# A data-dependent loop of layer steps: first two steps written out ahead of a shallower loop nest

## The diff under test

The helper `active_steps` was a context manager around one body. Now each engine's body is a function `step`, and the helper calls it three times in the program: once behind a first test of `code`, once behind a second test inside the first, and once inside two nested loops of 4 and 8 rounds with a test in each (2 + 4 x 8 steps are at least 33). What a step does is as it was, and the registers that count steps go on across the copies. The number of times that the step's instructions stand in each engine's program goes from one to three.

```diff
--- before.py
+++ after.py
@@ -5,7 +5,7 @@
 
 
 
-from contextlib import ExitStack, contextmanager
+from contextlib import ExitStack
 
 import concourse.bass as bass
 from concourse import mybir
@@ -29,7 +29,7 @@
 PS_ = SIDE + 2
 PADF = 904
 NB, NOPS, HID = 33, 19, 128
-STEPS = (3, 4, 3)
+STEPS = (4, 8)
 
 WARM = dict(inputs=6, means=4, deviations=4, choice=8, weights=8, exponentials=5, sums=2, copies=10)
 OPW = 1024
@@ -70,22 +70,26 @@
 DVE_UPTO = [g - a for g, a in enumerate(ACT_UPTO)]
 
 
-@contextmanager
-def active_steps(e, code):
-
-
-    assert STEPS[0] * STEPS[1] * STEPS[2] >= NB
-    with e.Fori(0, STEPS[0]):
-        with e.If(e.snap(code, min_val=0, max_val=4 * NB + 7) > 0):
-            with e.Fori(0, STEPS[1]):
-                with e.If(e.snap(code, min_val=0, max_val=4 * NB + 7) > 0):
-                    with e.Fori(0, STEPS[2]):
-                        c = e.snap(code, min_val=0, max_val=4 * NB + 7)
+def active_steps(e, code, step):
+
+
+    def taken():
+        return e.snap(code, min_val=0, max_val=4 * NB + 7)
+
+    assert 2 + STEPS[0] * STEPS[1] >= NB
+    with e.If(taken() > 0):
+        step(taken())
+        with e.If(taken() > 0):
+            step(taken())
+            with e.Fori(0, STEPS[0]):
+                with e.If(taken() > 0):
+                    with e.Fori(0, STEPS[1]):
+                        c = taken()
                         with e.If(c > 0):
-                            yield c
+                            step(c)
                         e.nop()
                 e.nop()
-        e.nop()
+
 
 
 def build(nc, x, par, con, ws1, wa1c, wa1r, ws2, wa2c, wa2r, amt, fmt, fwa, fwb, aw,
@@ -245,7 +249,8 @@
             sp.reg_mov(code, sp.snap(raw) & (OPW - 1))
             chosen = sp.alloc_register("sp_chosen")
             sp.reg_mov(chosen, 1)
-            with active_steps(sp, code) as c:
+            def step(c):
+
                 op = NOPS - (sp.snap(raw, min_val=0, max_val=(NOPS + 1) * OPW - 1) >> OPW.bit_length() - 1)
                 sp.reg_mov(which, (NB - (c >> 2)) * NOPS + op)
                 w = sp.snap(which, min_val=0, max_val=NB * NOPS - 1)
@@ -264,6 +269,8 @@
                 sp.reg_add(chosen, chosen, 1)
                 sp.load(raw, KINT[0:1, 0:1], bass_reorder=False)
                 sp.reg_mov(code, sp.snap(raw) & (OPW - 1))
+
+            active_steps(sp, code, step)
 
             sp.wait_ge(s["ln_out"], 8)
             for b in range(NIMG):
@@ -394,7 +401,8 @@
             a.reg_mov(na, 0); a.reg_mov(nf, 0)
             chosen = a.alloc_register("a_chosen")
             a.reg_mov(chosen, 1)
-            with active_steps(a, code) as c:
+            def step(c):
+
                 with a.If((c & 1) > 0):
                     k = a.snap(na, min_val=0, max_val=NB)
 
@@ -444,6 +452,8 @@
                 a.reg_add(chosen, chosen, 1)
                 a.load(code, KINT[0:1, 0:1], bass_reorder=False)
                 a.reg_mov(code, a.snap(code) & (OPW - 1))
+
+            active_steps(a, code, step)
 
             a.activation(WSM[:, 44:45], con_("eps6", 1), ACT.Sqrt)
             norm(2, "eps6")
@@ -763,7 +773,8 @@
             chosen = v.alloc_register("v_chosen")
             v.reg_mov(chosen, 1)
             v.reg_mov(na, 0); v.reg_mov(nf, 0)
-            with active_steps(v, code) as c:
+            def step(c):
+
                 past()
                 look_ahead()
                 with v.If((c & 1) > 0):
@@ -831,6 +842,8 @@
                 v.load(code, KINT[0:1, 0:1], bass_reorder=False)
                 v.reg_mov(code, v.snap(code) & (OPW - 1))
 
+            active_steps(v, code, step)
+
             norm(2, X, lambda h: half(XN, h))
 
             def hold(src, recip, low, high, tmp):
@@ -981,7 +994,8 @@
             t.reg_mov(na, 0); t.reg_mov(nf, 0)
             chosen = t.alloc_register("t_chosen")
             t.reg_mov(chosen, 1)
-            with active_steps(t, code) as c:
+            def step(c):
+
                 keep_warm(WARM["weights"])
                 with t.If((c & 1) > 0):
                     k = t.snap(na, min_val=0, max_val=NB)
@@ -1105,6 +1119,8 @@
                 t.load(code, KINT[0:1, 0:1], bass_reorder=False)
                 t.reg_mov(code, t.snap(code) & (OPW - 1))
 
+            active_steps(t, code, step)
+
             n = t.snap(chosen, min_val=1, max_val=NB + 1)
             t.wait_ge(s["x2_ready"], n)
             norm(2, X)
```

## The program it belongs to

```python
am[1:8, [0,1,2,10,11,12,13]] = fm[1:8, ...] = True      # attention and feed-forward
fm[0, :] = True                                         # block 0: feed-forward only
am[8, [14,15,8,9]] = fm[8, [14,15,8,9]] = True
fm[16:32, [3, 4]] = True
am[32, [10,11,12,13]] = True
fm[32, [5,6,7,2,4,10,11,12,13]] = True

def step(h, p):
    op = jnp.argmax(h[0, 0, :NOPS])
    q, k, v = h @ p['wq'][op], h @ p['wk'][op], h @ p['wv'][op]
    attn = softmax(einsum('bqd,bkd->bqk', q, k) * scale)
    y = einsum('bqk,bkd->bqd', attn, v) @ p['wo'][op]
    h = jnp.where(p['am'][op], y, h)
    z = relu(h @ p['w1'][op] + p['b1'][op]) @ p['w2'][op] + p['b2'][op]
    h = jnp.where(p['fm'][op], z, h)
    return h, None

x = x + conv_0(ln_c(x));  t = tokens(x)
t = t + scan(step, ln_t(t), blocks)      # the 33 blocks
x = image(t);  x = x + conv_1(ln_c(x));  t = tokens(x)
return image(t + spectral(ln_t(t)))
```

## The kernel as it stood

| | |
|---|---|
| median of 3 runs | 394.86 us (394.32 to 395.18) |
| the profiled execution | 392.9 us, its span 391.1 us |
| mean granted TensorE clock | 0.976 |
| busy share: TensorE matmul, VectorE, ScalarE | 89%, 60%, 42% |
| chain that ended last | PE 79%, DVE 11%, issue 6%, ACT 2% |
| first decision to the first operation behind the loop on TensorE | 153.1 to 253.7 us |
| instruction queues | q8: 42 packets, 0.69 MB; q14: 6 packets, 0.05 MB |

### Profiler output for the unedited kernel

The page is one execution under the profiler, slowest core; times in us unless marked ns, Lnnn a source line. Parts: engine busy times, 40 slices in busy tenths (PEclk is TensorE's granted clock), DMA queues, the critical chain, the costliest instruction groups (busy, mean ns, idle before and its releaser), DMA issues.

```text
span 391.1 us, 11384 instructions
## 1 busy us (share of the span) xinstructions
PE 348.5 (89%) x5049; PEld 201.0 (51%) x5049; DVE 232.9 (60%) x287; ACT 165.2 (42%) x158; POOL 18.9 (5%) x37
## 2 busy tenths in 40 slices
PE   8798999999999978797559998477799999999995
PEld 7434557743333337283123343353656677777884
DVE  2778999999999975456994794256412111111112
ACT  2851997878888812211007775212311111121111
POOL 4380000000000020000000000000000000000000
PEclk9899999999999999779999999989999999999999
DMA  5619000000000035000000000000040000000001
GB/s 160 206 22 328 5 2 2 2 2 3 2 2 2 2 139 195 11 18 2 0 2 0 2 2 0 2 0 2 19 106 3 3 3 3 3 3 3 3 3 43
DMA packets 10152, 12.79 MB, mean 33 GB/s; under 512 B 4086, under 2 KB 8952, under 8 KB 10104
## 3 DMA queue, kind: packets, MB, share of 16 engines
q1 hardware_dynamic: 9160, 8.85, 7.3%
q0 software_dynamic: 800, 3.00, 2.3%
q10 hardware_dynamic: 144, 0.20, 0.1%
HBM read 10.44 MB, written 0.40 MB: 28 GB/s over the span
## 4 chain that ended last, share of the span: by engine, by line
PE 79%; DVE 11%; issue 6%; ACT 2%; DMA 1%; DVEq 1%; SPq 0%; ACTq 0%
PE PS L875 79%; DVE TOPS L775 4%; DVE RSC L506 1%; DMA W1R<-in_fwa 1%; DVE TMP L695 0%; DVE pool_ L721 0%; DVE pool_ L544 0%; ACT SDC L325 0%; DVEq L776 0%; ACT pool_ L423 0%; DVE QZ L537 0%; DVE TMP L838 0%; DVE TMP L839 0%; ACT TMP L454 0%; DVE pool_ L823 0%
## 5 line engine op out<-in xcount | busy, mean ns | idle before, releaser
L875 PE MATMUL PS<-pool_,CON 128*32 128x392 f32 (+2 forms) x1320 | 111.6, 497 | 0.9 <-DVE pool_ L721 0.4
L382 ACT ACTIVATE pool_<-TMP,WA 128x3136 f32<-128x3136 f32 x27 | 78.1, 2926 | 12.3 <-PE PS L875 11.4
L721 DVE TENSOR_SCALAR pool_<-TMP,WA 128x3136 f32<-128x3136 f32 x45 | 81.1, 1848 | 0.8 <-PE PS L875 0.7
L875 PEld LDWEIGHTS PS<-pool_,CON 128*32 128x32 f32 (+1 forms) x1320 | 49.6, 111 | 60.9 <-issue 47.4
L864 DVE COPY pool_<-PS 128x392 f32<-128x392 f32 x32 | 18.1, 567 | 83.2 <-PE PS L875 83.2
L470 ACT ACTIVATE pool_<-PS 128x392 f32<-128x392 f32 x32 | 15.9, 498 | 85.0 <-PE PS L875 85.0
L875 PE MATMUL PS<-HE,WS 128*32 128x136 f32 (+3 forms) x1024 | 46.3, 333 | 0.8 <-DVE WS L859 0.8
L875 PE MATMUL PS<-pool_,WS 128*32 128x392 f32 (+3 forms) x1024 | 46.4, 333 | 0.0
L875 PEld LDWEIGHTS PS<-HE,WS 128*32 128x32 f32 x1024 | 32.3, 111 | 15.5 <-issue 9.6
L875 PEld LDWEIGHTS PS<-pool_,WS 128*32 128x32 f32 x1024 | 33.0, 110 | 13.9 <-issue 8.2
L875 PE MATMUL PS<-CON 128*128 128x196 f32 (+1 forms) x186 | 35.9, 342 | 1.1 <-DVE TOPS L775 0.8
(11 more groups left out here) (206 smaller groups left out, 277.6 us busy)
## 6 DMA issues: line engine op xcount, KB each, us to landing
pool_<-in_pho SPq DMA_DIRECT2D x1, 3144.0 KB, 10.4
HE<-in_phe SPq DMA_DIRECT2D x1, 3136.0 KB, 12.4
QZ<-CW SPq DMA_DIRECT2D x12, 98.0 KB, 2.2
CW<-in_cw POOLq DMA_DIRECT2D x2, 576.0 KB, 5.4
CON<-in_con POOLq DMA_DIRECT2D x1, 732.5 KB, 5.8
out_y<-Y SPq DMA_DIRECT2D x1, 392.0 KB, 2.4
CON<-in_con POOLq DMA_DIRECT2D x1, 337.0 KB, 3.6
CQ<-in_ws SPq DMA_DIRECT2D x16, 9.0 KB
```

The lines of the kernel that those rows point to most:

```text
L382: a.activation(RING[:, g % RG, :, :].rearrange("p b (r c) -> p b r c", r=SIDE), window(n // CQ), ACT.Abs, bias=WA2[:, n:n + 1], scale=-1.0 ...
L721: v.tensor_scalar(RING[:, g % RG, :, :].rearrange("p b (r c) -> p b r c", r=SIDE), window(n // CQ), WA2[:, n:n + 1], None, ALU.max).then_i ...
L875: return t.matmul(out_, lhsT, rhs, start=start, stop=stop, skip_group_check=True)
```

## Expected

The prediction took the way out of the loops, all on the chain, as the largest place. From 394.9 us it took 1.3 us there and 0.3 us at the first step, giving 393.3 us, between 390.8 and 396.6.

## Timing with the edit

New time over old: 1.0057, so slower.

The changed kernel took 397.08 us, median of 22 runs, beside 393.85 us for the kernel before in as many runs: a ratio of 1.0057, with a 95% interval from 1.0032 to 1.0081. It is slower. The medians are over all runs, while a ratio and its interval leave out the runs that lie more than 1.5% above the fastest of the same kernel. The profiled execution took 395.73 us, with a span of 393.8 us.

The account below looks back on a forecast made before the run.

Parts of the forecast that it names:

- 1.3 us saved on the way out of the loops: Behind the last decision: two failing tests fewer save 1.1 us on ScalarE, about 1.3 us on TensorE, all on the chain.
- 0.3 us on the way into the first step: Into the first step: SyncE passes one test instead of three before issuing W1R's transfer, which sets the start; 0.3 us saved.
- 0.53 us a failing test: ScalarE's way out: 3.15 us spent on six failing tests, one inner, three middle, two outer; 0.53 us each.
- the prediction's own scaling: Way out: ScalarE's 1.1 us saving becomes about 1.3 us on TensorE if its slower way scales alike.
- The rival that the prediction named: Way out: jumps over the never-run third copy cause one or two fetch stalls, about 396.5 us; slower by over 0.2%, chance 0.24.
- The row that it rested on: First step: TensorE stood for 1.70 us, nine matmuls behind its first jump over the attention part.
- The granted clock was expected as a bonus: Second norm: a shorter gap in front of it could keep the clock up and give a little more; no size given.
- The second step: near nothing: From first to second step: next to nothing gained, as TensorE is filled with its own 34 matmuls up to 175.08.

Follow-up runs that it names:

- all seven kernels: The kernel before, the changed kernel (1.0057) and five variants of TensorE's loops or third copy, at 1.0009, 1.0045, 0.9917, 0.9970 and 0.9929 of the kernel before.
- the first four experiments: Against the changed kernel: TensorE's old loops 1.0009, no third copy on TensorE 0.9917, one test over it 0.9970; against the kernel before: TensorE alone changed 1.0045.

## Afterwards

### Why the prediction was wrong

The prediction was 393.3 us, faster, from 1.3 us saved on the way out of the loops and 0.3 us on the way into the first step. The kernel came out 0.57% slower (ratio 1.0057, interval 1.0032 to 1.0081): 397.08 us against 393.85 us. "Way out" is here the time from VectorE's last decision, that no block is left, to TensorE's first matmul behind the loops.

**The step that failed: the sum for TensorE's way out held only the saved tests.** The prediction took 0.53 us a failing test from ScalarE, let TensorE save 1.3 us for two tests fewer, and put the jump over the third copy at nothing in the sum, leaving it to a rival. On ScalarE the saving came: its way out went from 4.55 to 3.17 us, 1.38 us less where 1.1 us was predicted. On TensorE the way out grew from 6.20 to 7.45 us. With the third copy taken out of TensorE's program and four failing rounds over one empty instruction left in, it was 3.94 us. So the rounds alone would have saved 2.26 us, more than predicted, and the missing term is 3.51 us for jumping over a copy of the step that never ran. The 1.3 us was also not what the prediction's own scaling gives: TensorE's 6.06 us to ScalarE's 4.41 us makes 1.5 us of 1.1 us. That changes nothing in the outcome.

**The main cause of the slowdown is the third copy in TensorE's program: on the way out TensorE jumps over it into instructions that have to be fetched first.** The copy alone is shown to cost the time: the changed kernel, without the copy on TensorE and with the four rounds kept, took 0.9929 of the time before (0.9893 to 0.9966), well apart from 1.0057 (1.0032 to 1.0081). By the two ratios that is about 5 us (an estimate), of which 3.51 us stand on the way out; where the rest arises was not located. One test over the third copy, in no loop, gave a way out 2.70 us longer than no copy at all, the test included. With TensorE alone put back to the old loops the way out was 6.17 us and the time 1.0009 of that before; with TensorE alone changed they were 7.17 us and 1.0045. These two ratios are less firm by themselves, as their intervals reach the neighbouring result.

That it is a fetch rests on the instruction packets. Two of 16 KB came on the way out in the changed kernel, one with a single test over the copy, and none in the four kernels where TensorE jumps over no unused copy. With the single test the packet started 2.6 us before TensorE's first matmul, and in the first step of all seven kernels the matmuls went on 2.2 to 2.7 us after such a packet. The Trainium skill, in "Runtime: NRT & Kernel Launch", section "Instruction fetch mechanics", says that a taken branch to a target outside the window held on chip forces a DMA fetch before execution goes on. The packets and the 2.70 us agree with it. Why the second packet came in the changed kernel, and what each of the two cost, was not separated.

**The rival that the prediction named had the right mechanism and was given too little weight (0.24).** It put one or two stalls of 1.70 us on the way out and the time at 396.5 us, 1.6 us over the 394.9 us that it started from; the ratio measured makes 2.2 us. That its total came so near is in part luck. Its two stalls, 3.4 us, are close to the 3.51 us of the copy, but it foresaw neither the 1.76 us that the first step gained nor a loss outside the way out. The row that it rested on, 1.70 us without a matmul behind TensorE's first jump in the loop, was the only direct price of a jump into new instructions, and the changed kernel puts such a jump where TensorE runs out of work: its last 16 idle-filling matmuls end 5.41 us before the next useful one.

**The granted clock was expected as a bonus; what it cost stays open.** The profiled execution lost 1.25 us on the way out, and by the end of it was not behind, as it had gained 1.76 us in the first step. All that it lost, 2.84 us, lies after it, in equal work up to the first matmul on HE, at a lower clock: 0.87 and 0.88 of full speed in two stretches that were at 0.92 and 1.00 before. This loss cannot be put down to the longer way out. With TensorE alone put back to the old loops and a way out of 6.17 us, the same work took 34.13 us at a granted clock of 0.87, as long as in the changed kernel (33.98 us, 0.87), while the kernel before took 31.14 us at 0.95. In both profiled executions the clock fell to 0.5, the lower level of 1.2 GHz, in the gap. Before, it was back after the norm's first four matmuls, and in the changed kernel only after the eight idle-filling ones behind them (2.73 us instead of 1.52 us), but with the old loops those took 2.82 us too. With no gap at all the norm's first four matmuls took 1.48 us instead of 2.98 us, at 1.00. Over all runs the median of the mean granted clock was 0.971 for the changed kernel, 0.973 with TensorE alone changed, 0.978 with TensorE put back, 0.981 for the kernel before (in the runs beside the first four experiments), but also 0.976 with no third copy, the fastest by its ratio. A lower clock is part of the result; how much of it the change causes is not shown.

**The first step gained more than predicted, and elsewhere.** Predicted were 0.3 us by an earlier transfer of W1R; the first step became 1.76 us shorter. With only SyncE, ScalarE and VectorE changed, the transfer was issued 0.46 us sooner, but the step took 15.42 us, nearly the 15.63 us of before, as TensorE was not ready sooner. With TensorE alone changed it took 13.81 us. TensorE now starts on W1R 0.47 us sooner after the decision, gets 12 matmuls issued before it stops for instructions, not 9, stops 1.31 us instead of 1.70 us, and has 4 left in place of 7 (0.93 us for 1.69 us). Fewer control instructions ahead of that place are the likely reason; where the instructions lie was not varied by itself. About 0.5 us is the granted clock: the 16 matmuls that follow, on W2S, took 2.45 us instead of 2.94 us, as the clock had fallen to 0.5 before the stop ended in the kernel before, and only after it in the changed one.

**The second step: near nothing, as predicted** (+0.26 us), with TensorE full of its own idle-filling matmuls.

### What to carry to other kernels

Writing iterations out shortens the control on the way in, but a general copy kept behind them for rare cases sits between the last step taken and the code that follows, and the failing test has to jump over it into instructions that were not yet fetched. Price that jump on each engine by itself and look for its instruction packets in the stretch: what one engine gains (ScalarE here, 1.38 us) says nothing of another (TensorE, 1.25 us lost). Where the likely number of iterations is known, the likely exit should run straight on. The kernel without a third copy on TensorE shows what this is worth, 0.9917 of the time, but it cannot take a third step; one that runs straight on and keeps the general copy elsewhere was not built.

### What the runs showed of the hardware

A failing test with its loop round is not small: two fewer, with one loop level fewer, saved ScalarE 1.38 us, and four over one empty instruction cost TensorE 2.06 us beyond what its queued matmuls hid. Six failing tests over a TensorE body that had just run took 6.20 and 6.17 us with no 16 KB packet started on the way (one had started 0.15 us ahead of it in the one run, none within 2.9 us in the other), while one test over a copy that had not run, with one such packet, took 2.70 us more than none. A stop of TensorE for instructions ended 2.2 to 2.7 us after the start of a 16 KB packet in the first step of seven kernels. Work placed straight behind the last step was issued while the idle-filling matmuls still ran, and no gap was left.
